# Attention, even steps: ScalarE's second exponentials ahead of a logarithm, and a normalisation one step later on VectorE

## The chip, the cores and the metric

The kernel runs on one core of a Trainium2 chip. The metric is the device time of one execution in microseconds (us), as the median of several runs. A core has TensorE (PE, matrix products and transposes), VectorE (DVE), ScalarE (ACT), GpSimd (POOL) and SyncE (SP, which here only issues DMA transfers). Each engine works through its own instructions in the order in which they are written; between engines they wait on semaphores.

## What is computed

One decoder layer on x of 8 sequences (B) of 128 rows (S) and 256 columns (D): three stages, each added to its input and normalised by row.

```python
x = layernorm(x + attention(x))          # 16 heads of 16, LoRA updates on Wq, Wk, Wv, Wo
x = layernorm(x + xattn(x, k, bias, ctx, ctx))   # causal convolution of v*x2 with k, times x1, summed
x = layernorm(x + ffn(x))                # 8 experts of 128 hidden units, the best 4 of each row are summed
# attention:
scores = einsum('bhqd,bhkd->bhqk', q, k) * SCALE
out = einsum('bhqk,bhkd->bhqd', softmax(scores), v)
# layernorm:
(x - mean) / sqrt(var + 1e-5)
```

## The kernel before

Everything is in float32 (the experts as split products). Attention runs in 16 steps n, two for each sequence: b = n // 2 and c = n % 2, where c picks eight of the sixteen heads. An even step has c = 0. The eight heads of a step stand in two PSUM banks (t = 0 and 1) of four heads each. The order of each engine's work is written out by hand, in one loop over n for each engine.

Of one step's data: TensorE makes the scores (`scores`, line 1001), DVE the negative row maximum (`row_bound`, 656), ACT four exponentials per bank with their row sums (`exp(n, t)`, 267), TensorE turns the four blocks of a bank in place (`turn(n, t)`, 1017), ACT copies the first bank out (`turned_out`, 277) and DVE the second (`turned_out`, 686), and TensorE multiplies by v (`weigh`, 1025). Once both steps of a sequence are done, DVE divides (`attn_out`, 695; the inverse sums come by `inverse`, `spread`, TensorE's `turn_inverse`, 1041, and `inv_out`, 682), TensorE projects (`project_o`, 1049), and DVE adds the residual and takes the row statistics (`residual`, 704, `statistics`, 596) two sequences behind the scores.

The normalisation of x1 = x + attention(x) goes through three engines. DVE makes -0.5 (variance + eps) in line 612. ACT takes its logarithm (`log_variance`, 290) and an exponential of that as a guess of the inverse root (`guess_root`, 295). POOL refines it by a Newton step (`inverse_root`, 416: lines 421, 423 and 425). DVE normalises (`x1_norm`, 632: line 629). Then POOL gates it (`gate_direct`, 473) and TensorE turns it (`turn_x1`, 1060), and ACT copies that out (`vT_out`, 286) for the convolutions.

In an even step n with b >= 2 the engines have this order. TensorE: turn(n, 0), scores(n + 1), weigh(n - 1), turn_inverse(b - 1), turn(n, 1), project_qk, project_v, sum_channels. ACT: exp(n, 0), the two copies of `qk_out`, the logarithm of sequence b - 2, vT_out, the guess, exp(n, 1), turned_out(n). DVE: turned_out(n - 1), residual and statistics of b - 2, the row bounds of step n + 1, inv_out, x1_norm(b - 2). POOL: mask_keys (412), inverse_root(b - 2), with_bias (467), and for b = 3 to 6 one part of the split of the expert weights (`weights_lo`, 479: line 484). In the odd step after it DVE has turned_out, attn_out(b - 1), direct_out (709), the row bounds, v_out, inverse and spread; TensorE has turn, scores, weigh(n), turn, project_qk, project_o and turn_x1. `weigh` of an even step waits for attn_out of the sequence before (`attnT_ready`).

In the last steps POOL begins the products for the convolutions (`products`, 451: line 458) and TensorE the convolutions themselves (`convolve`, 1071). Behind attention come sixteen heads of convolutions for either half of the sequences, and the experts.

Of the kernel before, what the change touches and what calls it, by code (L numbers as in the profile page):

```python
# [57 lines left out]
def program(nc, x, xT, ctx_rows, ctx_cols, WT, loraB, loraA, bqk, bvo, skip_bias, toep, ffnT, wgT, consts, out):  # L58
    with ExitStack() as stack:
# [190 lines left out]
        def _(act):  # L250
# [5 lines left out]
            def qk_out(m):  # L256

                b, c = m // C, m % C
                ps = ps_attn if m == 1 else ps_qk
                at = c if m > 1 else 0  # L260
                act.wait_ge(qk_done, m + 1)
                nc.scalar.activation(qT[:, b % 2, c], ps[:, 2 * at * S:(2 * at + 1) * S], ACT.Identity,
                                     bias=bq_scaled[:, c:c + 1], scale=SCALE).then_inc(qk_ready, 1)
                nc.scalar.activation(kT[:, b % 2, c], ps[:, (2 * at + 1) * S:(2 * at + 2) * S], ACT.Identity,  # L264
                                     bias=bqk_sb[:, K, c:c + 1]).then_inc(qk_ready, 1)

            def exp(n, t):

                b, c = n // C, n % C
                act.wait_ge(bound_ready, 2 * n + t + 1)  # L270
                for r in range(GH):
                    ins = nc.scalar.activation(probs[:, c, t, r * S:(r + 1) * S], ps_heads[c][t][:, r * S:(r + 1) * S],  # L272
                                               ACT.Exp, bias=bound[:, c, t, r:r + 1],
                                               accum_out=prob_sum[:, b % 2, c, t, r:r + 1])
                ins.then_inc(probs_ready, 1)

            def turned_out(n):
                c = n % C
                act.wait_ge(turned_done, 2 * n + 1)
                if n >= C:  # L280

                    act.wait_ge(pv_done, n - C + 1)
                nc.scalar.copy(probsT[:, c, 0:GH].rearrange("p r s -> p (r s)"), ps_heads[c][0][:]
                               ).then_inc(probsT_ready[0], 1)

            def vT_out(b):
                act.wait_ge(vT_done, b + 1)
                nc.scalar.copy(vT[:, b].rearrange("p c s -> p (c s)"), ps_v[:, D:2 * D]).then_inc(vT_ready, 1)

            def log_variance(call, n, at=0):  # L290

                act.wait_ge(var_ready, call + 1)
                nc.scalar.activation(logs[:, at:at + n], nw_h[:, at:at + n], ACT.Ln, scale=-2.0).then_inc(logged, 1)  # L293

            def guess_root(call, n, at=0):

                act.wait_ge(logged, call + 1)
                nc.scalar.activation(rstd[:, at:at + n], logs[:, at:at + n], ACT.Exp, scale=-0.5).then_inc(guessed, 1)

            def weights_hi(part, second):  # L300

                nc.scalar.copy(ffn_hi[:, bass.ds(W_PART * part, W_PART)],
                               ffn_sb[:, bass.ds(W_PART * (part - W_PARTS // 2 * second), W_PART)]).then_inc(w_hi_ready, 1)
# [8 lines left out]
            for n in range(CHUNKS):  # L312
                b, c = n // C, n % C
                exp(n, 0)
                if n + 2 < CHUNKS:
                    qk_out(n + 2)
                if c == 0 and b >= 2:
                    log_variance(b - 2, 1)
                    if b >= 3:
                        vT_out(b - 3)  # L320
                    guess_root(b - 2, 1)
                exp(n, 1)
                turned_out(n)
                if c == 1 and 2 <= b < 2 + W_PARTS // 2:
                    if b == 2:
                        act.wait_ge(ld_ffn, 16)
                    weights_hi(b - 2, 0)
# [264 lines left out]
        def _(dve):  # L592
# [3 lines left out]
            def statistics(rows, at=0):  # L596

                n = len(rows)
                dve.drain()  # L600
                for u, r in enumerate(rows):
                    nc.vector.bn_stats(stats[:, at + u], r)  # L602
                variances(n, at)
# [23 lines left out]
            def layernorm(rows, outs, ready, at=0):  # L627
                for u, (r, o) in enumerate(zip(rows, outs)):
                    nc.vector.tensor_scalar(o, r, moments[:, at + u, 0:1], rstd[:, at + u:at + u + 1], ALU.subtract,
                                            ALU.mult).then_inc(ready, 1)  # L630

            def x1_norm(b):

                dve.wait_ge(newton, ROOT_ONE * (b + 1))
                if b >= 2:
                    dve.wait_ge(base_ready, b - 1)
                layernorm([x1[:, b]], [x1_now[:, b % 2]], x1_ready)
# [18 lines left out]
            def row_bound(n, t):  # L656

                c = n % C
                dve.wait_ge(scores_done, 2 * n + t + 1)
                if n >= C:  # L660

                    dve.wait_ge(probs_ready, 2 * (n - C) + t + 1)
                nc.vector.tensor_reduce(bound[:, c, t], ps_heads[c][t][:].rearrange("p (h k) -> p h k", h=GH), AX.X,  # L663
                                        ALU.max, negate=True).then_inc(bound_ready, 1)

            def inverse(b):

                dve.wait_ge(probs_ready, 2 * C * (b + 1))
                if b > 0:
                    dve.wait_ge(inv_spread, b)  # L670
                nc.vector.reciprocal(inv_sum[:], prob_sum[:, b % 2].rearrange("p c t r -> p (c t r)")
                                     ).then_inc(inv_ready, 1)
# [9 lines left out]
            def inv_out(b):  # L682
                dve.wait_ge(inv_turned, b + 1)
                nc.vector.tensor_copy(invT[:], ps_attn[:, D:2 * D]).then_inc(invT_ready, 1)

            def turned_out(n):
                c = n % C
                dve.wait_ge(turned_done, 2 * n + 2)
                if n >= C:

                    dve.wait_ge(pv_done, n - C + 1)
                nc.vector.tensor_copy(probsT[:, c, GH:2 * GH].rearrange("p r s -> p (r s)"), ps_heads[c][1][:]
                                      ).then_inc(probsT_ready[1], 1)

            def attn_out(b):

                dve.wait_ge(pv_done, C * b + C)
                dve.wait_ge(invT_ready, b + 1)
                if b > 0:
                    dve.wait_ge(o_done, b)  # L700
                nc.vector.tensor_tensor(attnT[:].rearrange("p c s -> p (c s)"), ps_attn[:, 0:D], invT[:], ALU.mult
                                        ).then_inc(attnT_ready, 1)

            def residual(b):

                dve.wait_ge(o_done, b + 1)
                nc.vector.tensor_tensor(row(x1, b), ps_o[:, 0:D], row(x_sb, b), ALU.add).then_inc(x1_summed, 1)

            def direct_out(b):

                dve.wait_ge(blocks_done, b + 1)
                nc.vector.tensor_tensor(row(direct, b), ps_o[:, D:2 * D], row(ctx_r, b), ALU.mult
                                        ).then_inc(direct_ready, 1)
# [36 lines left out]
            for n in range(CHUNKS):  # L750
                b, c = n // C, n % C
                if n > 0:
                    turned_out(n - 1)
                if c == 0:
                    if b >= 2:
                        dve.wait_ge(xb_ready, b - 1)
                        residual(b - 2)
                        statistics([x1[:, b - 2]])
                elif b >= 1:
                    attn_out(b - 1)  # L760
                    if b == 3:
                        dve.wait_ge(ld_ctx_rows, 16)
                    if b >= 3:
                        direct_out(b - 3)
                if 0 < n < CHUNKS - 1:
                    for t in range(TILES):
                        row_bound(n + 1, t)
                if c == 0:
                    if b >= 1:
                        inv_out(b - 1)  # L770
                    if b >= 2:
                        x1_norm(b - 2)
                else:
                    if b + 1 < B:
                        v_out(b + 1, (b + 1) % 2)
                    if n == CHUNKS - 1:
                        dve.wait_ge(ld_ctx_cols, 16)
                        query(0, 0, 0, 0, True)
                        query(0, 1, 1, 1, True)
                        gather(0, 0, 0, 0)  # L780
                    inverse(b)
                    spread(b)
# [530 lines left out]
```

## Time and profile before

| | us |
|---|---|
| median of 3 runs | 207.88 (206.64 to 208.11) |
| the profiled execution | 207.44 |
| its span, first to last instruction | 205.6 |
| busy: PE, DVE, POOL, ACT | 185.4, 154.1, 121.9, 103.5 |
| attention's even steps with b = 2 to 7 | from 33.1 to 92.8 of the span |

The span is what the timeline of the profile covers; all starts below are counted from its first instruction. A matmul's drawn length is modelled and overlaps with its successor, so that a group's start is surer than its end. What stands in brackets at the end of a timeline row is the idle time of that engine just before it and what ended that idle time.

### The profile page before, as it was taken

To read this page: it belongs to the slowest core of one execution; us is meant where nothing else is said; L and a number is where in the kernel's file an instruction comes from. 1 tells how busy PE (TensorE), PEld (TensorE's weight loads), DVE (VectorE), ACT (ScalarE), POOL (GpSimd) and SP (SyncE) were. 2 spreads that over 40 slices of the span, in tenths; PEclk is the share of its full clock that TensorE was granted. 3 is DMA by queue.
4 is the path that set the end of the run, shared out by engine and by line. 5 is a ranking of instruction groups with operands and counts; after the bars stand their busy time and mean duration, and the time that the engine had idled before them with its cause. 6 is when DMAs were issued, how large, how long until landed. Compare 5 with 4: busy or idle time off the path is not lost.

```text
span 205.6 us, 4393 instructions
## 1 busy us (share of the span) xinstructions
PE 185.4 (90%) x1292; PEld 140.3 (68%) x1292; DVE 154.1 (75%) x366; ACT 103.5 (50%) x432; POOL 121.9 (59%) x174
## 2 busy tenths in 40 slices
PE   7899999898989898979888999899999799999940
PEld 7568576666766675546464556456999799999930
DVE  0472559485867676787897899999899688986893
ACT  2265986969595978673114000043242684454410
POOL 2122354547476675968368999997744468656520
PEclk9997999999999999999999999999999999999997
DMA  5699600130000000501112233221000000010102
GB/s 148 174 310 390 265 26 3 43 88 5 0 0 5 0 0 10 201 0 51 54 51 77 77 102 106 78 85 42 0 3 0 0 5 2 0 56 0 51 0 102
DMA packets 10805, 13.40 MB, mean 65 GB/s; under 512 B 1537, under 2 KB 9857, under 8 KB 10401
## 3 DMA queue, kind: packets, MB, share of 16 engines
q1 hardware_dynamic: 10320, 13.09, 20.2%
q8 instruction: 10, 0.16, 0.4%
q10 hardware_dynamic: 464, 0.07, 0.2%
q14 instruction: 11, 0.08, 0.1%
HBM read 12.10 MB, written 1.05 MB: 64 GB/s over the span
## 4 chain that ended last, share of the span: by engine, by line
PE 31%; DVE 12%; issue 4%; DVEq 2%; ACT 1%
PE bank L1078 9%; PE bank L1197 4%; PE bank L1079 4%; PE bank L1198 4%; PE bank L1199 4%; DVE x_sb L904 3%; PE bank L1175 2%; DVE z L720 1%; DVE x_sb L825 1%; DVE stats L925 1%; ACT x_sb L345 1%; DVE stats L602 1%; DVEq L600 1%; DVE vT L729 1%; PE bank L1166 1%
## 5 line engine op out<-in xcount | busy, mean ns | idle before, releaser
L272 ACT ACTIVATE probs<-bank,bound 128x128 f32<-128x128 f32 x128 | 45.8, 393 | 5.1 <-DVE bound L663 5.1
L412 POOL TENSOR_TENSOR kM<-kT,const_sb 128x512 f32<-128x512 f32 x15 | 15.6, 1039 | 34.4 <-ACT kT L264 34.4
L559 POOL TENSOR_TENSOR hT_lo<-probs,hT_hi 128x256 fp32r<-128x256 f32 x32 | 23.7, 742 | 20.0 <-ACT hT_hi L369 11.5
L1078 PE MATMUL bank<-kv,toep_sb 128*128 128x512 f32 x64 | 33.1, 599 | 0.9 <-DVE z L720 0.7
L458 POOL TENSOR_TENSOR kv<-vT,ctx_c 128x512 f32<-128x512 f32 (+1 forms) x32 | 33.4, 1065 | 0.2 <-PE bank L1079 0.2
L663 DVE TENSOR_REDUCE bound<-bank 128x4 f32<-128x512 f32 x32 | 20.6, 686 | 15.4 <-PE bank L1014 15.4
L272 ACT ACTIVATION_READ_ACCUMULATOR probs<-bank,bound 128x1 f32 x128 | 29.8, 233 | 0.0
L904 DVE SCALAR_TENSOR_TENSOR x_sb<-bank,weight,x_sb 128x256 f32<-128x256 f32 (+1 forms) x64 | 26.9, 476 | 3.1 <-PE bank L1199 2.4
L1022 PE MATMUL bank<-const_sb,probs 128*128 128x128 f32 x128 | 20.7, 288 | 6.2 <-ACT probs L272 6.1
L293 ACT ACTIVATE logs<-nw_h 128x1 f32<-128x1 f32 (+2 forms) x14 | 2.9, 207 | 46.0 <-DVE nw_h L612 46.0
L720 DVE TENSOR_TENSOR z<-bank,ctx_c 128x512 f32<-128x512 f32 x32 | 21.2, 682 | 2.8 <-PE bank L1079 2.1
L1022 PEld LDWEIGHTS bank<-const_sb,probs 128*128 128x128 f32 x128 | 15.4, 146 | 10.7 <-ACT probs L272 8.1
L369 ACT ACTIVATE probs<-bank 128x256 f32<-128x256 f32 x32 | 12.2, 383 | 20.7 <-PE bank L1199 20.5
L1079 PEld LDWEIGHTS bank<-kv,toep_sb 128*128 128x128 f32 x64 | 12.2, 190 | 15.3 <-issue 15.3
L729 DVE TENSOR_REDUCE vT<-z 128x64 f32<-128x512 f32 (+1 forms) x32 | 20.8, 673 | 0.0
L1197 PE MATMUL bank<-x2T_hi,ffn_lo 128*128 128x256 f32 x64 | 18.6, 290 | 1.1 <-ACT hT_hi L369 1.1
L1014 PE MATMUL bank<-kM,qT 64*128 64x512 f32 x64 | 18.1, 640 | 1.1 <-ACT kT L264 0.8
L1079 PE MATMUL bank<-kv,toep_sb 128*128 128x256 f32 x64 | 19.1, 379 | 0.0
L1197 PE MATMUL bank<-ffn_hi,hT_lo 128*128 128x256 f32 x64 | 18.2, 284 | 0.1
L1198 PE MATMUL bank<-x2T_lo,ffn_hi 128*128 128x256 f32 x64 | 18.1, 283 | 0.0
L1199 PE MATMUL bank<-x2T_hi,ffn_hi 128*128 128x256 f32 x64 | 18.1, 282 | 0.0
L1199 PE MATMUL bank<-ffn_hi,hT_hi 128*128 128x256 f32 x64 | 18.0, 282 | 0.0
(106 smaller groups left out, 413.8 us busy)
## 6 DMA issues: line engine op xcount, KB each, us to landing
toep_sb<-in_toep SPq DMA_DIRECT2D x32, 128.0 KB, 2.1
ffn_sb<-in_ffnT SPq DMA_DIRECT2D x2, 1024.0 KB, 8.2
xT_sb<-in_xT SPq DMA_DIRECT2D x8, 128.0 KB, 5.1
x_sb<-in_x SPq DMA_DIRECT2D x1, 1024.0 KB, 8.3
ctx_r<-in_ctx_rows SPq DMA_DIRECT2D x1, 1024.0 KB, 10.3
ctx_c<-in_ctx_cols SPq DMA_DIRECT2D x1, 1024.0 KB, 10.8
out<-x SPq DMA_DIRECT2D x8, 128.0 KB, 1.7
w_sb<-in_WT SPq DMA_DIRECT2D x2, 256.0 KB, 3.6
```

The lines of the kernel that those rows point to most:

```text
L272: ins = nc.scalar.activation(probs[:, c, t, r * S:(r + 1) * S], ps_heads[c][t][:, r * S:(r + 1) * S], ACT.Exp, bias=bound[:, c, t, r:r + 1 ...
L458: nc.gpsimd.tensor_tensor(kv[:, slot].rearrange("p (m j i) -> p m j i", i=CH, j=CH), at(vT).unsqueeze(2).to_broadcast(shape), at(ctx_c).un ...
L559: nc.gpsimd.tensor_tensor(hT_lo[:, u], hT[:, u], hT_hi[:, u].bitcast(F32), ALU.subtract).then_inc(h_split, 1)
L720: nc.vector.tensor_tensor(z[:, par % 2].rearrange("p (m j i) -> p m j i", i=CH, j=CH), ps_conv[par][:].rearrange("p (m j i) -> p m j i", i ...
L729: nc.vector.tensor_reduce(mixT[:, half(n), :, bass.ds(CH * h, CH)].rearrange("p b c i -> p (b c) i"), z[:, par % 2].rearrange("p (m j i) - ...
L904: nc.vector.scalar_tensor_tensor(out=row(x2, 2 * p + u), in0=ps_expert[e % EXPERT_BUFS][:, u * D:(u + 1) * D], scalar=row(weight, 2 * p + ...
L1022: last = turn_block(ps_heads[c][t][:, r * S:(r + 1) * S], probs[:, c, t, r * S:(r + 1) * S], ident)
L1078: mm(ps_conv[slot][:], near, kv[:, slot], start=True, stop=False)
L1079: mm(chunk(ps_conv[slot][:], 1), far, chunk(kv[:, slot], 0), start=False, stop=True).then_inc(conv_done, 1)
L1197: mm(out, lo, rhs_hi, start=start, stop=False)
L1198: mm(out, hi, rhs_lo, start=False, stop=False)
L1199: return mm(out, hi, rhs_hi, start=False, stop=stop)
```

## The change

ACT, in an even step with b >= 2: exp(n, 1) and turned_out(n) are issued ahead of the logarithm of sequence b - 2, and vT_out ahead of that logarithm (before, between logarithm and guess). In all other steps ACT's order is as before. DVE: x1_norm(b - 2) leaves the end of the even step and stands in the odd step that follows, behind turned_out and ahead of attn_out(b - 1). The odd step's b is the same, so the sequence normalised and the buffer `x1_now[:, b % 2]` are the same too. No instruction is added or taken away.

```diff
@@ ACT
                 exp(n, 0)
                 if n + 2 < CHUNKS:
                     qk_out(n + 2)
+                exp(n, 1)
+                turned_out(n)
                 if c == 0 and b >= 2:
-                    log_variance(b - 2, 1)
                     if b >= 3:
                         vT_out(b - 3)
+                    log_variance(b - 2, 1)
                     guess_root(b - 2, 1)
-                exp(n, 1)
-                turned_out(n)
@@ DVE
                 elif b >= 1:
+                    if b >= 2:
+                        x1_norm(b - 2)
                     attn_out(b - 1)
@@
                 if c == 0:
                     if b >= 1:
                         inv_out(b - 1)
-                    if b >= 2:
-                        x1_norm(b - 2)
```

## Rows read from the trace of the kernel before

**Rows 1.** Busy time by stretches: us, then each engine's busy us (instructions), clock, DMA

```profile
65.34:76.19 10.85, 9.92 (x89) 7.09 (x87) 7.49 (x18) 8.77 (x42) 6.97 (x11) 1.00 0.01 2
```

**Rows 2.** Who waited for whom: us in total, times, the longest

```profile
PE bank L1022 <- ACT probs L272: 6.1, 7, 1.2
```

**Rows 3.** Timeline, TensorE, from even step n = 10: start, length, line, operation, [idle before]

```profile
65.34 0.60 PE L1022 MATMUL bank<-const_sb,probs 128*128 128x128 f32 x4
...
67.50 0.44 PE L1046 MATMUL bank<-const_sb,inv_wide 128*128 128x128 f32 x2
68.87 0.66 PE L1022 MATMUL bank<-const_sb,probs 128*128 128x128 f32 x4 [0.93 <-ACT probs L272]
...
71.56 0.60 PE L1022 MATMUL bank<-const_sb,probs 128*128 128x128 f32 x4
...
73.14 0.65 PE L1036 MATMUL bank<-probsT,vz 128*32 128x128 f32 x16
...
75.97 0.38 PE L1067 MATMUL bank<-const_sb,x_now 128*128 128x128 f32 x2
76.19 0.60 PE L1022 MATMUL bank<-const_sb,probs 128*128 128x128 f32 x4
```

**Rows 4.** Timeline, ACT, the same even step

```profile
64.75 0.39 ACT L264 ACTIVATE kT<-bank,bqk_sb 128x128 f32<-128x128 f32 x1
66.85 0.20 ACT L293 ACTIVATE logs<-nw_h 128x1 f32<-128x1 f32 x1 [1.71 <-DVE nw_h L612]
...
67.32 0.36 ACT L272 ACTIVATE probs<-bank,bound 128x128 f32<-128x128 f32 x1
...
68.69 0.60 ACT L283 COPY probsT<-bank 128x512 f32<-128x512 f32 x1
69.15 0.41 ACT L272 ACTIVATE probs<-bank,bound 128x128 f32<-128x128 f32 x1
```

**Rows 5.** Timeline, DVE, the same even step and the start of the odd one

```profile
66.67 0.15 DVE L612 TENSOR_SCALAR nw_h<-moments 128x1 f32<-128x1 f32 x1
67.03 1.29 DVE L663 TENSOR_REDUCE bound<-bank 128x4 f32<-128x512 f32 x2 [0.21 <-PE bank L1014]
68.24 0.41 DVE L684 COPY invT<-bank 128x256 f32<-128x256 f32 x1
68.57 0.58 DVE L629 TENSOR_SCALAR x_now<-x,moments,rstd 128x256 f32<-128x256 f32 x1
69.57 0.69 DVE L692 COPY probsT<-bank 128x512 f32<-128x512 f32 x1 [0.42 <-PE bank L1022]
70.17 0.41 DVE L701 TENSOR_TENSOR attnT<-bank,invT 128x256 f32<-128x256 f32 x1
```

**Rows 6.** Timeline, POOL, the same even step

```profile
67.50 0.19 POOL L421 TENSOR_TENSOR nw_a<-rstd 128x1 f32<-128x1 f32 x1 [1.24 <-ACT rstd L298]
...
68.28 0.72 POOL L467 TENSOR_TENSOR x_sb<-x_sb,bvo_sb 128x256 f32<-128x256 f32 x1
68.96 1.33 POOL L484 TENSOR_TENSOR ffn_lo<-ffn_sb,ffn_hi 128x512 fp32r<-128x512 f32 x1
```

**Rows 7.** Timeline, TensorE: turn_inverse and turn(n,1), first and last of six even steps

```profile
35.30 0.44 PE L1046 MATMUL bank<-const_sb,inv_wide 128*128 128x128 f32 x2
36.76 0.66 PE L1022 MATMUL bank<-const_sb,probs 128*128 128x128 f32 x4 [1.02 <-ACT probs L272]
...
89.00 0.44 PE L1046 MATMUL bank<-const_sb,inv_wide 128*128 128x128 f32 x2
90.60 0.66 PE L1022 MATMUL bank<-const_sb,probs 128*128 128x128 f32 x4 [1.16 <-ACT probs L272]
```

**Rows 8.** Timelines, DVE and POOL: SBUF copies beside POOL's products, and x1_norm alone

```profile
95.08 2.08 POOL L458 TENSOR_TENSOR kv<-vT,ctx_c 128x512 f32<-128x512 f32 x2
...
96.23 1.08 DVE L679 COPY inv_wide<-inv_sum 128x256 f32<-128x256 f32 x1
...
103.13 0.40 DVE L629 TENSOR_SCALAR x_now<-x,moments,rstd 128x256 f32<-128x256 f32 x1
```

## The prediction, before the changed kernel was seen

> **What bounds the kernel now.** I read the busy time by stretches first. In one attention period (an even and an odd step, 10.85 us; the three in the middle are alike) TensorE is busy 9.92 us, ScalarE (ACT) 8.77, DVE 7.49 and POOL 6.97, at a granted clock of 1.00 [rows 1]. So TensorE sets the pace here, and 0.93 us of a period is left on it. The view of who waits for whom names those: before the transposes of line 1022 TensorE stood idle 6.1 us in 7 gaps, all released by ACT's exponentials [rows 2]. Six of the gaps are those below, one in each even step from b = 2 on.
>
> The timelines of one period, engine by engine, show why. Call its even step n. TensorE starts turn(n,0) at 65.34, the two transposes of turn_inverse at 67.50, and turn(n,1) only at 68.87, after a gap of 0.93 [rows 3]. turn(n,1) needs the second four exponentials. ACT issues in order: after the copy at 64.75 it sits 1.71 us in front of the logarithm at 66.85, which waits for the variance; the exponentials come behind that, from 67.32 to 68.69 [rows 4]. The variance is late because DVE makes it only at 66.67, from a residual that itself needs TensorE's output projection [rows 5].
>
> **ACT's new order.** Nothing is added or removed: nine instructions of an even step (four exponentials, their four sums, one copy) are issued ahead of the logarithm. By [rows 4] the copy of 64.75 is drawn 0.39 long, so exp(n,1) can start at 65.14 at the latest. The four take 68.69 - 67.32 = 1.37, so turned_out(n) starts at 66.51. Its transposes, turn(n,0), are over at 65.34 + 0.60 = 65.94 [rows 3], so it needn't wait; it gives way after 69.15 - 68.69 = 0.46, at 66.97. By then the variance is there, 66.67 + 0.15 = 66.82 [rows 5]. vT_out, logarithm and guess took 67.32 - 66.85 = 0.47, so ACT is free at 67.44. The next exponentials, exp(n+1,0), need the first of two bounds, 67.03 + 1.29/2 = 67.68 [rows 5]: they start at about 67.75 in place of 69.15. The guess is 0.12 later than before (67.44 against 67.32), and so is POOL's root behind it.
>
> **What TensorE gains.** exp(n,1) is done at about 66.7 (66.51 and some 0.2 for the tail of the last one, drawn 0.36 long), so turn(n,1) can follow turn_inverse directly. How soon? Two bounds. By the modelled ends it is the idle time itself, 0.93 [rows 3]. By the starts: in the odd step two transposes of the same shape start at 75.97 and the next four at 76.19, 0.22 later, though the two are drawn 0.38 long [rows 3]; by that turn(n,1) starts at 67.72, a gain of 68.87 - 67.72 = 1.15. I take the starts, because that pair is this very sequence of instructions without the wait. Six even steps have the gap. The first gains 36.76 - 35.30 - 0.22 = 1.24, the last 90.60 - 89.00 - 0.22 = 1.38 [rows 7], the four between them as in [rows 3]. Sum by starts 1.24 + 4 x 1.15 + 1.38 = 7.22 us; by ends 1.02 + 4 x 0.93 + 1.16 = 5.90.
>
> **Does the rest keep up?** A period must now go in 10.85 - 1.15 = 9.70, with TensorE still the last to arrive. ACT's 8.77 per period lies under that, DVE's and POOL's work far under [rows 1]. In order: turn(n+1,0) moves from 71.56 to 70.41 [rows 3]; exp(n+1,0) ends at 67.75 + 1.37 + 0.2 = 69.3, 1.1 early. SP's second load of the expert weights waits for POOL's fourth weights_lo, so it only moves forward with the steps. After the last even step the work of DVE and POOL is released by TensorE's projections, so I let it move as a whole.
>
> **x1_norm one step later.** It leaves its place behind inv_out (68.57, 0.58 long) for the one behind turned_out(n) and ahead of attn_out; its wait for POOL's root goes with it. turned_out(n) can start when inv_out ends, 68.24 + 0.41 = 68.65, and takes some 0.6 (it was followed after 0.60 by attn_out at 70.17, from 69.57); so x1_norm starts at about 69.25 [rows 5]. The root is long there: it began at 67.50 and POOL went on to other work at 68.28 [rows 6]. Queued behind x1_norm are attn_out, direct_out and the row bounds. TensorE waits for the first of them in weigh(n), at 73.14 - 1.15 = 71.99 [rows 3]. Alone x1_norm takes 0.40 [rows 8], so attn_out, 0.41 long [rows 5], would end near 70.1. From the other side: x1_norm now lies beside POOL's weights_lo (from 68.96, 1.33 long) in place of with_bias (0.72) [rows 6], and POOL can hold up DVE. A copy of as many elements took 1.08 at 96.23 beside two products that took 2.08 from 95.08, and it ended 0.15 after them [rows 8]. Held until 70.29, x1_norm ends by 70.45 and attn_out by 70.85, still 1.1 early. So I cost the edit at nothing: the slack before weigh(n) hides it, and without that cover it would cost up to the 1.33 of a weights_lo. Its gain is nothing too, since in its old place it lay ahead of a turned_out(n) that waited for TensorE anyway.
>
> The Trainium skill, "SBUF — State Buffer", section "SBUF: two separate sides", says that VectorE and GpSimd share a port pair as an exclusive lock, held for a whole instruction, while the loser blocks. The trace agrees: the copy of 1.08 ended as POOL's products did. By that rule this edit alone would make DVE wait some 0.6 longer in four steps, and cost 2.4 of the 7.22 if nothing hid it; by the rows it is hidden.
>
> **Rivals.** (1) The gain of a step is only the idle by ends: 207.44 - 5.90 = 201.5. For it: the transposes after a gap are drawn 0.66 long and not 0.60, so starts may not tell all; against it, the 0.22 pair. (2) The last step gives its gain back: there POOL runs two products back to back, x1_norm is held behind both, and the queries and the spread copy slip with it: 207.44 - 7.22 + 1.38 = 201.6. For it, the 1.08 row; against, two products are 0.75 longer than a weights_lo, and the slack above was 1.1. (3) The change doesn't do what it says: the wait for the variance goes along with the logarithm and now holds exp(n+1,0), so that TensorE loses at turn(n+1,0) what it won: 207.4. It decides once ACT is free later than 70.41 - 1.57 = 68.84; I have 67.44. (4) The other side: DVE issues in order, so an x1_norm that waits for a late root stops attn_out, and that weigh(n). With x1_norm and attn_out taking 0.8, the root may come as late as 71.2; I have 68.3 to 68.4. Beyond that TensorE loses one for one, in six steps. To be 2.1 us (1%) slower than before takes (7.22 + 2.1)/6 = 1.55 a step, a root 4.3 late: 209.5. Against it, the root follows the guess at once (67.50 behind 67.32) [rows 4, 6].
>
> **How the numbers follow.** The profiled execution took 207.44 (span 205.6), 0.44 under the median of the runs, 207.88, and inside their spread of 206.64 to 208.11. Forecast: 207.44 - 7.22 = 200.2; half of the 0.44 put on it makes 200.4. Chances: the forecast 0.60, rival 1 0.20, rival 2 (alone or with 1) 0.11, rival 3 0.05, rival 4 0.04. Faster by over 1% (about what a measurement here can tell from no change): 0.91; within 1%: 0.05; slower: 0.04. The range goes down by what the lowest run lies under the profiled one, 0.80: 199.4. It goes up to rivals 1 and 2 together, 207.44 - 5.90 + 1.16 = 202.7, and 0.3 for the runs' spread: 203.0. Rivals 3 and 4 are left out.
>
> **What would show it.** After the change line 1022 has no gap released by ACT in even steps, and turn(n,1) starts 0.22 after turn_inverse; a period takes 9.70; the logarithm's 1.71 is gone; exp(n+1,0) waits for its bound, if for anything; and from the convolutions behind attention to the end the length stays. Wrong would be a new gap of TensorE: before weigh(n) it is x1_norm, before turn(n+1,0) the logarithm, behind the last even step the products.

## The result and the profile after

The changed kernel takes 201.01 us in the median (199.90 to 201.88), the kernel before, run beside it, 208.00. The ratio is 0.9649, with a 95% interval of 0.9607 to 0.9692: 3.5% faster. A second set of runs of the same kernel gave 0.9667 (0.9634 to 0.9700). The profiled execution took 201.88 with a span of 200.1.

The busy time by stretches, one period as in [rows 1], then the last even step up to turn(15,1) and the rest, in the kernel after (us, then each engine's busy us, clock, DMA):

```profile
63.12:72.83 9.71, 9.71 (x88) 7.10 (x87) 8.16 (x18) 9.01 (x44) 6.93 (x11) 1.00 0.01 2
...
81.87:91.05 9.18, 8.52 (x64) 5.14 (x65) 8.51 (x18) 5.93 (x29) 7.44 (x12) 1.00 0.13 42
91.05:200.10 109.05, 97.35 (x607) 78.31 (x605) 93.30 (x228) 34.83 (x105) 71.54 (x99) 0.97 0.14 42
```

The last two stretches in the kernel before:

```profile
86.37:96.61 10.24, 8.73 (x64) 5.12 (x65) 8.14 (x18) 5.71 (x29) 8.37 (x13) 1.00 0.09 26
96.61:205.60 108.99, 97.43 (x607) 78.25 (x605) 93.89 (x229) 34.81 (x105) 70.11 (x98) 0.99 0.14 42
```

A period went from 10.85 to 9.71, and TensorE is now drawn busy for all of it. Behind attention the length stayed: 108.99 before, 109.05 after, at a granted clock of 0.99 and 0.97. The starts of turn(n,0) give the gain of each of the six even steps with the odd one behind it: 10.50 to 9.27 (33.14 to 43.64 before, 34.45 to 43.72 after), 1.23; then 1.15, 1.15, 1.14 and 1.14; and in the last 10.24 to 9.18, 1.06. The sum is 6.87. The spans differ by only 5.5 because this profiled execution was 1.31 later than the one before when its first such step began (34.45 against 33.14); more on that at the end.

TensorE after, from even step n = 10 (the counterpart of [rows 3]):

```profile
63.12 0.60 PE L1022 MATMUL bank<-const_sb,probs 128*128 128x128 f32 x4
...
65.29 0.44 PE L1046 MATMUL bank<-const_sb,inv_wide 128*128 128x128 f32 x2
65.57 0.60 PE L1022 MATMUL bank<-const_sb,probs 128*128 128x128 f32 x4
66.00 1.06 PE L987 MATMUL bank<-xT_sb,w_sb 128*128 128x128 f32 x8
...
68.19 0.60 PE L1022 MATMUL bank<-const_sb,probs 128*128 128x128 f32 x4
...
69.78 0.65 PE L1036 MATMUL bank<-probsT,vz 128*32 128x128 f32 x16
```

turn(n,1) follows turn_inverse after 0.28; there is no gap left in brackets. ACT in the same step (compare [rows 4]):

```profile
62.54 0.39 ACT L264 ACTIVATE kT<-bank,bqk_sb 128x128 f32<-128x128 f32 x1
62.79 0.40 ACT L272 ACTIVATE probs<-bank,bound 128x128 f32<-128x128 f32 x1
...
64.16 0.64 ACT L283 COPY probsT<-bank 128x512 f32<-128x512 f32 x1
...
64.89 0.29 ACT L293 ACTIVATE logs<-nw_h 128x1 f32<-128x1 f32 x1
...
65.54 0.37 ACT L272 ACTIVATE probs<-bank,bound 128x128 f32<-128x128 f32 x1
```

The exponentials come straight behind the copy, and the logarithm has no wait in front of it. DVE and POOL (compare [rows 5, 6]):

```profile
64.45 0.15 DVE L612 TENSOR_SCALAR nw_h<-moments 128x1 f32<-128x1 f32 x1
...
66.35 0.68 DVE L692 COPY probsT<-bank 128x512 f32<-128x512 f32 x1
66.95 1.43 DVE L629 TENSOR_SCALAR x_now<-x,moments,rstd 128x256 f32<-128x256 f32 x1
68.30 0.41 DVE L701 TENSOR_TENSOR attnT<-bank,invT 128x256 f32<-128x256 f32 x1
...
66.96 1.27 POOL L484 TENSOR_TENSOR ffn_lo<-ffn_sb,ffn_hi 128x512 fp32r<-128x512 f32 x1
```

x1_norm is 1.43 long, and ends 0.15 after weights_lo (66.95 + 1.43 = 68.38 against 66.96 + 1.27 = 68.23). attn_out ends at 68.71, 1.07 ahead of weigh(n) at 69.78.

In the last even step TensorE does wait, for something that the prediction had not named there. After, around turn(14,0) at 81.87, POOL, DVE and TensorE:

```profile
81.23 2.13 POOL L458 TENSOR_TENSOR kv<-vT,ctx_c 128x512 f32<-128x512 f32 x2
...
81.46 0.98 DVE L679 COPY inv_wide<-inv_sum 128x256 f32<-128x256 f32 x1
82.36 0.68 DVE L692 COPY probsT<-bank 128x512 f32<-128x512 f32 x1
...
83.19 1.13 PE L1014 MATMUL bank<-kM,qT 64*128 64x512 f32 x4 [0.66 <-DVE probsT L692]
```

The spread copy, 0.98 long beside POOL's products, stands ahead of turned_out(13), and scores(15) wait 0.66 for that. The same place in the kernel before, around turn(14,0) at 86.37:

```profile
85.41 2.14 POOL L458 TENSOR_TENSOR kv<-vT,ctx_c 128x512 f32<-128x512 f32 x2
...
85.96 0.66 DVE L679 COPY inv_wide<-inv_sum 128x256 f32<-128x256 f32 x1
...
87.37 1.13 PE L1014 MATMUL bank<-kM,qT 64*128 64x512 f32 x4 [0.34 <-DVE probsT L692]
```

There the wait was 0.34 and the spread copy 0.66 long.

### The profile page after: what moved, and what is told of

Same layout as the page of the kernel before. It is cut to its first block, busy times and chain, and to the rows that moved or that the text cites. A ratio compares the mean times of both kernels' runs of the same rounds, so it can differ in the third digit from the quotient of the medians.

```text
span 200.1 us, 4393 instructions
## 1 busy us (share of the span) xinstructions
PE 186.3 (93%) x1292; PEld 141.6 (71%) x1292; DVE 156.2 (78%) x366; ACT 105.0 (52%) x432; POOL 121.9 (61%) x174
## 3 DMA queue, kind: packets, MB, share of 16 engines
HBM read 12.10 MB, written 1.05 MB: 66 GB/s over the span
## 4 chain that ended last, share of the span: by engine, by line
PE 36%; DVE 10%; issue 3%; DVEq 1%; ACT 1%
PE bank L1078 12%; PE bank L1079 6%; PE bank L1197 5%; PE bank L1198 5%; PE bank L1199 5%; DVE x_sb L904 3%; PE bank L1175 2%; DVE stats L925 1%; ACT x_sb L345 1%; DVE x_sb L825 1%; DVE z L720 1%; PE bank L1157 1%; PE bank L1166 1%; PE bank L1057 1%; DVE x L629 1%
## 5 line engine op out<-in xcount | busy, mean ns | idle before, releaser
L1078 PE MATMUL bank<-kv,toep_sb 128*128 128x512 f32 x64 | 33.1, 598 | 1.0 <-DVE z L720 0.8
L272 ACT ACTIVATION_READ_ACCUMULATOR probs<-bank,bound 128x1 f32 x128 | 28.1, 220 | 0.0
L1022 PE MATMUL bank<-const_sb,probs 128*128 128x128 f32 x128 | 19.6, 277 | 0.3 <-ACT probs L272 0.3
L1014 PE MATMUL bank<-kM,qT 64*128 64x512 f32 x64 | 19.0, 670 | 0.7 <-DVE probsT L692 0.7
L987 PE MATMUL bank<-xT_sb,w_sb 128*128 128x128 f32 x128 | 18.7, 296 | 0.0
L987 PEld LDWEIGHTS bank<-xT_sb,w_sb 128*128 128x128 f32 x128 | 17.2, 209 | 2.1 <-issue 2.1
```

The lines of the kernel that those rows point to most:

```text
L987: last = mm(ps[:, (2 * at + mat) * S:(2 * at + mat + 1) * S], w_sb[:, mat, d, c * 128:(c + 1) * 128], xT_sb[:, b % XT_BUFS, d], start=(d = ...
L1078: mm(ps_conv[slot][:], near, kv[:, slot], start=True, stop=False)
```

## The experiments

The theory: TensorE sets the pace of attention, and the logarithm's wait in front of exp(n,1) was its one gap in a period; ACT's new order closes that, and x1_norm lies in slack wherever it stands. The rivals: x1_norm's move is needed or costs something; ACT is as tight as TensorE; the last step's missing part has another cause.

**One part alone: ACT's order.**

```diff
  # DVE as in the kernel before; on ACT, in short:
+ exp(n, 1)
+ turned_out(n)
  if c == 0 and b >= 2: vT_out, log_variance, guess_root   # before: log_variance, vT_out, guess_root
- exp(n, 1)
- turned_out(n)
```

> ACT's new order alone; x1_norm stays at the end of the even step. Theory: ACT's order brings the whole gain and x1_norm lies in slack in either place. In the even step from 63.12 of the changed kernel, POOL's root is in at 66.33; x1_norm at its old place would start near 66.4, end near 67.2 beside with_bias, and turned_out(n) would end near 67.8, still ahead of scores(n+2) at 68.72. So: period 9.70, ratio to before 0.965 give or take 0.004, 201 us. Rival (x1_norm's move is needed): waiting for the root it holds DVE's turned_out(n) past 68.72, TensorE gets a gap before scores(n+2) of 0.3 to 0.5 in each of six steps, 203 to 204 us, ratio 0.975 to 0.98.

Measured 201.41 us, ratio 0.9661 (0.9620 to 0.9703). The period:

```profile
63.15:72.85 9.70, 9.70 (x89) 7.09 (x87) 7.62 (x18) 9.00 (x44) 6.94 (x11) 1.00 0.01 2
```

DVE's x1_norm in its old place, and turned_out(n) behind it:

```profile
66.38 0.80 DVE L629 TENSOR_SCALAR x_now<-x,moments,rstd 128x256 f32<-128x256 f32 x1
67.10 0.68 DVE L692 COPY probsT<-bank 128x512 f32<-128x512 f32 x1
```

The whole gain is there without the move. turned_out(n) starts 0.72 later in its step than in the changed kernel (67.10 - 63.15 against 66.35 - 63.12) and still ends, at 67.78, 0.96 ahead of scores(n+2) at 68.74. The rival falls.

**One part alone: x1_norm's move.**

```diff
  # ACT as in the kernel before; on DVE:
+ x1_norm(b - 2)        # odd step, ahead of attn_out
- x1_norm(b - 2)        # even step, behind inv_out
```

> x1_norm's move alone; ACT's order as before. Theory: no change in time, ratio 1.000 give or take 0.004; the gap of 0.93 before turn(n,1) stays, the period stays 10.85, and x1_norm, now beside weights_lo, is drawn as long as 0.4 to 0.8 since it starts when weights_lo is nearly over. Rival (x1_norm's move brings a part of the gain): ratio under 0.995. Rival (it costs time, hidden in the changed kernel): ratio over 1.005.

Measured 208.10 us, ratio 1.0023 (0.9987 to 1.0059): no change. Who waited for whom:

```profile
PE bank L1022 <- ACT probs L272: 6.2, 7, 1.2
```

The period:

```profile
66.10:76.94 10.84, 9.91 (x88) 7.07 (x87) 7.31 (x18) 8.78 (x42) 6.91 (x11) 1.00 0.01 2
```

The gaps of [rows 2] are all there. On its own the move neither brings nor costs anything that these runs can tell from nothing. x1_norm was 0.40 long here: with the gap still in the step it started at 70.93, when weights_lo was nearly over (69.72, 1.27 long). So this kernel says nothing on what a hold by weights_lo costs; the kernels that take the hold away and double it, below, do.

**A smaller part of ACT's order: the exponentials without the copy.**

```diff
  # ACT, in short; DVE as in the changed kernel:
+ exp(n, 1)
  if c == 0 and b >= 2: log_variance, vT_out, guess_root
- exp(n, 1)
  turned_out(n)
```

> Only exp(n,1) goes ahead of the logarithm; the copy turned_out(n) stays behind the guess, and vT_out between logarithm and guess as before; x1_norm as in the changed kernel. Theory: it is the exponentials alone that TensorE waited for. The logarithm would wait from about 64.16 to 64.62 for the variance, the guess be 0.15 earlier, turned_out(n) start near 65.1 and end near 65.6, and exp(n+1,0) start near 65.6, where it starts in the changed kernel (65.54, released by its bound). So the period is 9.70 and the ratio to before 0.965 give or take 0.004. Rival (the copy's place matters, because scores(n+2) wait for it): a gap before scores(n+2), 0.975 or more.

Measured 200.73 us, ratio 0.9623 (0.9571 to 0.9674). ACT in the step that begins at 62.40:

```profile
63.92 0.20 ACT L293 ACTIVATE logs<-nw_h 128x1 f32<-128x1 f32 x1 [0.31 <-DVE nw_h L612]
...
64.38 0.58 ACT L283 COPY probsT<-bank 128x512 f32<-128x512 f32 x1
64.85 0.38 ACT L272 ACTIVATE probs<-bank,bound 128x128 f32<-128x128 f32 x1
```

The period:

```profile
62.40:72.11 9.71, 9.71 (x89) 7.10 (x88) 7.95 (x18) 8.90 (x44) 6.95 (x11) 1.00 0.00 0
```

Here the logarithm waits 0.31 again, and it costs nothing: exp(n+1,0) starts 2.45 behind turn(n,0), in the changed kernel 65.54 - 63.12 = 2.42. The four exponentials are the part of the change that matters.

**The hold on x1_norm taken away.**

```diff
  # POOL, weights_lo(b - 3, 0) for b = 3 to 6:
- end of the even step, behind with_bias
+ odd step, behind the key mask
```

> The changed kernel with POOL's weights_lo moved from the end of the even step to behind the key mask of the odd step, so that it no longer lies beside x1_norm. Theory (x1_norm's 1.43 us is a hold by POOL's weights_lo, and hidden): x1_norm takes 0.4 to 0.6 in the four steps with b = 3 to 6, attn_out ends 0.8 to 1.0 earlier, and the period stays 9.70; the time is that of the changed kernel within 0.4%, at most 0.6 us better where POOL's first products come 1.2 later and no longer hold the spread copy in front of scores(15). Rival (the hold costs time): the period falls below 9.6. Rival (x1_norm is long for another reason): it stays over 1.2.

Measured 201.00 us, ratio 0.9635 (0.9582 to 0.9688). DVE in the step that begins at 62.61:

```profile
66.44 0.40 DVE L629 TENSOR_SCALAR x_now<-x,moments,rstd 128x256 f32<-128x256 f32 x1
66.75 0.41 DVE L701 TENSOR_TENSOR attnT<-bank,invT 128x256 f32<-128x256 f32 x1
```

The period:

```profile
62.61:72.31 9.70, 9.70 (x88) 7.09 (x87) 7.56 (x19) 8.99 (x44) 6.91 (x11) 1.00 0.01 2
```

x1_norm is 0.40 again, so the 1.43 was a hold by weights_lo, and attn_out begins 1.0 earlier in its step. The period doesn't move: the hold was hidden. The gap before scores(15) was 0.41 here and 0.66 in the changed kernel; of the 0.6 held possible there, turn(14,0) to turn(15,1) gained 0.25 (8.93 against 9.18).

**How much room ACT has.** Copies into a tile that nothing reads, on ACT behind each guess with b >= 2:

```diff
  guess_root(b - 2, 1)
+ for u in range(3):                      # 8 in the second kernel
+     nc.scalar.copy(filler[:, u], warm[:])
```

> The changed kernel with three copies of 128x128 added on ACT behind the guess of each even step with b >= 2 (into a tile that nothing reads): 3 x 0.25 = 0.75 us of ACT work in six steps. Theory (TensorE sets the pace, ACT has about 1.1 us to spare before turn(n+1,0)): exp(n+1,0) starts 0.5 later, near 66.1 in place of 65.54, TensorE gets no gap, the period stays 9.70 and the time is that of the changed kernel, 201 us give or take 1. Rival (ACT is as tight as TensorE): 0.75 more per period, 6 x 0.75 = 4.5 us, 205.5.

> The same with eight copies: 2.0 us of ACT work in six steps, more than the slack. Theory: ACT's issue intervals sum to about 8.75 per period, with 2.0 to 10.75, so ACT takes over as the bound: period near 10.7, TensorE waits about 0.7 to 1.0 before line 1022 in a period, and the time is 4 to 6 us over the changed kernel, 205 to 207. Rival (ACT has more room than reckoned): under 203. Rival (ACT as tight as TensorE): 6 x 2.0 = 12 us, 213.

With three, 201.18 us and 0.966 (0.958 to 0.974); with eight, 203.78 us and 0.9785 (0.9737 to 0.9833). ACT's copies with three:

```profile
65.15 0.68 ACT L326 COPY filler<-warm 128x128 f32<-128x128 f32 x3
```

The period:

```profile
62.97:72.67 9.70, 9.70 (x89) 7.09 (x87) 8.14 (x18) 9.36 (x47) 6.92 (x11) 1.00 0.01 2
```

and with eight, where the transposes stand in line 1025 and the exponentials in line 273:

```profile
55.88 1.68 ACT L326 COPY filler<-warm 128x128 f32<-128x128 f32 x8
57.46 0.36 ACT L273 ACTIVATE probs<-bank,bound 128x128 f32<-128x128 f32 x1
...
59.01 0.66 PE L1025 MATMUL bank<-const_sb,probs 128*128 128x128 f32 x4 [0.39 <-ACT probs L273]
```

The period:

```profile
53.39:63.70 10.31, 9.93 (x89) 7.02 (x88) 7.40 (x18) 10.28 (x52) 6.97 (x10) 1.00 0.00 1
```

The copies were cheaper than expected: the three delay the next exponentials from 65.15 to 65.74, 0.59, the eight from 55.88 to 57.46, 1.58. Three fit in without a gap; eight make ACT the bound, at 10.31. Without the copies ACT's own work is then 10.31 - 1.58 = 8.73 a period, near the 8.75 reckoned, and ACT has about 9.70 - 8.73 = 0.97 to spare. TensorE now waits at turn(n+1,0), the place of rival 3. The total, 2.8 over the changed kernel by the medians, lay below the 4 to 6 forecast, and the period's 10.31 below 10.7: with 1.58 in place of 2.0, a period passes ACT's slack by 0.61 and not by 1.05. The total also hides a part: this profiled execution began its even steps early (33.12 against 34.45 in the changed kernel), and from there to turn(15,1) it took 59.85 against 56.60, 3.25 more. The rival that ACT is as tight as TensorE falls.

**How much room attn_out has.**

```diff
  x1_norm(b - 2)
+ nc.vector.tensor_scalar(spare[:], x1[:, b - 2], moments[:, 0, 0:1], rstd[:, 0:1], ALU.subtract, ALU.mult)
  attn_out(b - 1)
```

> The changed kernel with a second normalisation of the same row behind x1_norm on DVE (into a tile that nothing reads), ahead of attn_out. Theory (POOL holds it for whole instructions; weigh(n) has about 1.1 us of slack behind attn_out): in the steps with b = 3 to 6 the second one starts near 68.3 as POOL goes on with the key mask (68.19 to 69.28) and is held too, ending near 69.4; attn_out ends near 69.8, at the time of weigh(n) (69.78). So the slack is just used up: a gap before weigh(n) of at most 0.3 in four steps, 0 to 1.2 us over the changed kernel. Rival (x1_norm is already on the path): 1 us or more in each of the steps, 205 or more. Rival (x1_norm is merely slow, not held): two of 1.4, attn_out ends near 70.3, gaps of 0.5 in four steps, 203.

Measured 202.30 us, ratio 0.9714 (0.9656 to 0.9772). DVE, POOL and TensorE in the step that begins at 62.87:

```profile
66.69 1.41 DVE L630 TENSOR_SCALAR x_now<-x,moments,rstd 128x256 f32<-128x256 f32 x1
68.02 1.12 DVE L763 TENSOR_SCALAR spare<-x,moments,rstd 128x256 f32<-128x256 f32 x1
69.07 0.41 DVE L702 TENSOR_TENSOR attnT<-bank,invT 128x256 f32<-128x256 f32 x1
...
67.91 1.09 POOL L413 TENSOR_TENSOR kM<-kT,const_sb 128x512 f32<-128x512 f32 x1
...
69.63 0.64 PE L1038 MATMUL bank<-probsT,vz 128*32 128x128 f32 x16
```

The busy time of the period before it:

```profile
53.06:62.87 9.81, 9.77 (x89) 7.13 (x87) 9.08 (x19) 8.99 (x45) 6.97 (x11) 1.00 0.00 1
```

The second one is held by the key mask as the first was by weights_lo: it ends at 69.14, 0.14 after the mask (67.91 + 1.09 = 69.00). attn_out ends 1.02 later in its step than in the changed kernel, and weigh(n) starts 0.10 later: the period is 9.81. So the slack that hid x1_norm's hold was about 0.92, against the 1.1 reckoned, which left out the 0.15 between attn_out's end (69.07 + 0.41 = 69.48) and weigh(n)'s start (69.63). By that one more held instruction would cost its whole length; it was not run. From turn(4,0) to turn(15,1) the doubling cost 0.40 (57.00 against 56.60), within the 0 to 1.2 expected; the rest of the 1.3 between the medians lies inside the intervals.

**The last step's wait taken away.** For b = 6 alone, the inverse sums and their spread copy go behind the next step's statistics:

```diff
  # DVE, odd step 13
- inverse(6); spread(6)
  # even step 14
  turned_out(13); residual(5); statistics
+ inverse(6); spread(6)
```

> The changed kernel again, beside the two that follow, so that they share their runs of the kernel before: ratio 0.965 give or take 0.004; in the last even step TensorE waits 0.66 before scores(15) for DVE's turned_out(13).

> The changed kernel with the inverse sums of b = 6 and their spread copy moved on DVE from in front of turned_out(13) to behind the statistics of the next even step. Theory (the last step lost 0.3 of its predicted 1.38 because POOL's first products hold the spread copy, 0.98 long, in front of turned_out(13)): turned_out(13) ends near 81.9, the gap of 0.66 before scores(15) goes, the stretch from turn(14,0) to turn(15,1) takes 8.5 in place of 9.18, and the time is 0.4 to 0.7 us below the changed kernel's. Rival (the gap is set by something else, or comes back before turn_inverse(6) or the convolutions): the stretch stays over 9.0.

Beside each other: the changed kernel 201.32 us, ratio 0.9667 (0.9634 to 0.9700); this one 200.47 us, 0.9615 (0.9574 to 0.9657). The intervals overlap, so the trace decides; in the changed kernel's second profiled execution the wait before scores(15) was 0.65, as expected. DVE in the kernel with the copy moved:

```profile
80.45 0.68 DVE L692 COPY probsT<-bank 128x512 f32<-128x512 f32 x1
...
82.70 0.29 DVE L679 COPY inv_wide<-inv_sum 128x256 f32<-128x256 f32 x1
```

The stretch from turn(14,0) to turn(15,1):

```profile
81.13:89.58 8.45, 8.45 (x65) 5.11 (x65) 8.00 (x18) 5.78 (x29) 7.20 (x12) 1.00 0.15 47
```

turned_out(13) is done before turn(14,0) begins, the gap before scores(15) is gone, the spread copy is 0.29, and the stretch is 8.45 in place of 9.18. That is 0.73 less, where 0.4 to 0.7 was expected and the medians differ by 0.85. So the spread copy's place is the cause of the whole wait before scores(15), the 0.34 that the kernel before had and the 0.32 that the change added.

**And the next wait behind it.**

```diff
  # DVE, behind attention, in addition to the above
  attn_out(B - 1)
+ direct_out(B - 3)
  next_head(3)
- direct_out(B - 3)
```

> The same, and behind attention direct_out(5) ahead of the third convolution head on DVE, since TensorE's last project_o stood 1.11 us waiting for it (97.81 in the changed kernel). Theory: project_o(7) starts 1.0 to 1.2 earlier, and with TensorE the bound of the convolutions the time is 1.4 to 1.9 us below the changed kernel's: 199.3, ratio to before 0.957. Rival (DVE is as tight there and loses the same head later): as the kernel with the spread copy moved, or 0.5 us over it.

Measured 200.73 us, ratio 0.9606 (0.9561 to 0.9651): no better than without it. TensorE in the changed kernel:

```profile
97.81 1.10 PE L1057 MATMUL bank<-w_sb,attnT 128*128 128x256 f32 x4 [1.11 <-DVE skip_ctx L712]
103.89 0.41 PE L1067 MATMUL bank<-const_sb,x_now 128*128 128x128 f32 x2 [0.46 <-issue]
```

and in this one:

```profile
102.99 0.41 PE L1071 MATMUL bank<-const_sb,x_now 128*128 128x128 f32 x2 [1.64 <-issue]
```

project_o's wait of 1.11 is gone, and turn_x1's behind it has grown from 0.46 to 1.64. The view names no releaser there, but turn_x1 reads what DVE's x1_norm(7) writes, and that ends at 102.89, 0.10 before it. Counted from turn(15,1), turn_x1 starts at the same place in both (102.99 - 90.16 = 12.83, 103.89 - 91.05 = 12.84): moving a wait ahead within DVE's queue only handed it on here, as the rival said. So the last edit brings nothing over the spread copy moved alone, whose own gain over the changed kernel is shown by its stretch and not by its total.

## Why the prediction was right

The forecast was 200.4 in a range of 199.4 to 203.0; measured 201.01. Step by step, with the changed kernel's times put on the clock of the kernel before (plus 65.34 - 63.12 = 2.22):

| step of the prediction | forecast | measured |
|---|---|---|
| turned_out(n) starts, behind exp(n,1) | 66.51 | 66.38 |
| exp(n+1,0) starts, at its bound | 67.75 | 67.76 |
| turn(n,1) starts | 67.72 | 67.79 |
| turn(n+1,0) starts | 70.41 | 70.41 |
| x1_norm ends if held by weights_lo | 70.45 | 70.60 |
| attn_out ends then | 70.85 | 70.93 |
| weigh(n) starts | 71.99 | 72.00 |
| a period | 9.70 | 9.71 |

**The gain by starts or by ends.** The starts were right: 1.15 a step where the drawn gap was 0.93. But the pair that the 0.22 was taken from is not quite this sequence: turn(n,1) came 0.28 behind turn_inverse. What follows it came sooner (0.43 behind it, 68.87 to 69.37 or 0.50 in the kernel before; the transposes are drawn 0.60 and not 0.66). That these 0.06 and 0.07 cancel, so that 1.15 came out to the hundredth, is luck; that the starts count and not the drawn gap is not. Rival 1 falls.

**x1_norm.** It was costed at nothing because of slack, and was held as its upper bound said, for all of weights_lo. The slack was about 0.92 in place of 1.1, still enough. That its move brings nothing either, within the noise, is shown by the two kernels with one part each. In this kernel ACT's order alone would have done.

**The last step** is the term that was mis-sized: 1.38 forecast, 1.06 measured. Rival 2 looked in the right place for the right reason, POOL's products holding a copy on DVE, but one odd step too late: it was the spread copy of b = 6 ahead of turned_out(13), and not x1_norm. x1_norm was held in the last odd step too, but by one of the two products and not by both (1.15 long from 86.46), and that was hidden. The wait for turned_out(13) was there in the kernel before, 0.34 long, and the term left it out: it took only the gap before turn(14,1). It grew because POOL did not gain as much as TensorE: its products began 0.96 ahead of turn(14,0) before (85.41 against 86.37) and 0.64 ahead after (81.23 against 81.87), the spread copy 0.41 ahead in both, so that it was held 0.32 longer (0.66 and 0.98). In the kernel before POOL had idled 1.01 ahead of its key mask in that step, and after the change not at all. These 0.32 are what is missing from 1.38.

**Rivals 3 and 4** did not come about. The logarithm finds the variance ready in all even steps but the last, where it waits 0.45 and TensorE has no gap behind it; the 0.31 in the kernel without the copy's move cost nothing either. No root was late for x1_norm: in the step shown it was in at 66.33, and x1_norm started at 66.95.

**The total.** Six steps gave 6.87 of the forecast 7.22 (1.23 of 1.24, 4.58 of 4.60, 1.06 of 1.38), what lies behind them lost 0.06, and the medians differ by 6.99, which agrees within the noise. The forecast lay 0.6 low: about 0.3 by where it started (200.4 + 7.22 = 207.6, and the kernel before had a median of 208.00 beside the changed one), the rest by the gain.

## What to carry to other kernels

When an engine that issues in order waits for a late value, look for work behind it that is ready and that the bounding engine needs; moving that ahead was worth the distance between starts here, not the drawn gap. Then follow the new period through every other engine with its deadlines: here a wait of 0.31 us and holds of 1.0 lay in slack and cost nothing, while a gap that had been 0.34 doubled. An instruction that lies in slack can be moved for nothing, but how much slack is left is best known by filling it: the 1.1 read from the trace was about 0.92.

## What was not expected of the hardware

**The start of an execution varies by more than the change's smaller parts.** The LoRA products of line 969 begin at 3.91 in both profiled executions; in the kernel before they look like this

```profile
3.91 2.30 PE L969 MATMUL bank<-kv 16*128 16x256 f32 x8
```

and after, where nothing was changed near them, like this:

```profile
3.91 3.78 PE L969 MATMUL bank<-kv 16*128 16x256 f32 x8
```

The granted clock in the profile is 1.00 over both. In the kernel before it then reads 0.50, the lower of its two levels (1.2 and 2.4 GHz), from 15 to 18, after TensorE had idled 0.80 ahead of 9.47; in the changed kernel it reads 1.00 up to turn(4,0). Of the twelve profiled executions two were of the first kind, and turn(4,0) began between 33.1 and 34.5. What decides it was not tested. For that reason the stretches above are compared from their own starts, and a difference of 1 us between two spans is not put down to the kernel.
